# Eight dummy products of zeros ahead of the first QK pair, taken out

## The edit

The eight dummy products are taken out, and with them what served them alone: VectorE's memset of `x_lo`'s first half tile, TensorE's wait for it, VectorE's wait for the end of the dummies before it writes `x_lo` of tile 0, and the two semaphores. The `warm` helper stays, unused.

```diff
-        xl_zero, warm_done, xo_ok, g2_gm = sem("xl_zero"), sem("warm_done"), sem("xo_ok"), sem("g2_gm")
+        xo_ok, g2_gm = sem("xo_ok"), sem("g2_gm")
...
             pe.wait_ge(c0_in, 32)
             group_mean(7, mv1, 0, CT, g1_mean_in, 1, g1_mean)
-            pe.wait_ge(xl_zero, 1)
-            warm(2, 6, xl)
             group_var(7, gm, 0, CT, g1_var_in, 1, g1_var)
-            warm(6, 6, xl).then_inc(warm_done, 1)
...
-            vec.memset(xl[:, 0, half(0)], 0.0).then_inc(xl_zero, 1)
             vec.memset(ones_mean[:], 1.0 / (C * C)).then_inc(memsets, 1)
...
             for c in range(2):
                 dve.wait_ge(xh_a, c + 1)
                 step(x_norm(c))
-                if c == 0:
-                    dve.wait_ge(warm_done, 1)
                 vec.tensor_tensor(xl[:, c, :], xn[:, c, :], xh[:, c, :], ALU.subtract).then_inc(xl_d, 1)
```

## What the kernel has to compute

```python
# layer 0: per image, 1024 tokens of 512 channels
x   = group_norm(x, 32 groups) * gn1_scale + gn1_offset
q, k, v = split(w_qkv @ x + b_qkv)             # 8 heads of 64
att = softmax((q * s) @ (k * s).T); y = att @ v  # s = 64 ** -0.25
x   = x + group_norm(w_out @ y + b_out) * gn2_scale + gn2_offset
# layer 1
t = tokens(x)
t = t + linear_attention(rmsnorm(layernorm(t)))  # elu features, 8 heads, 4 kv heads
t = t + quantised_ffn(layernorm(t))              # sign(weight) matmul, rounded to sevenths
```

## Baseline

| | before |
|---|---|
| median of 3 runs | 389.03 us (388.94 to 389.14) |
| the profiled execution, slowest core (core 4), span | 387.3 us |
| its other cores | 367.2 to 387.3 us |
| TensorE busy | 351.6 us (91%) |
| VectorE busy | 244.9 us (63%) |
| ScalarE busy | 218.6 us (56%) |
| GpSimd busy | 207.6 us (54%) |

### Its profile

How to read it: one execution, slowest core, us unless ns; L and a number is a source line. 1 busy time by engine, 2 the same in 40 slices (tenths; PEclk the granted TensorE clock), 3 DMA queues, 4 the chain that set the end, 5 groups by cost and what they waited for, 6 DMA issues and landing times.

```text
span 387.3 us, 6991 instructions; the slowest of 8 cores (367.2 to 387.3 us)
## 1 busy us (share of the span) xinstructions
PE 351.6 (91%) x2949; PEld 186.1 (48%) x2949; DVE 244.9 (63%) x379; ACT 218.6 (56%) x271; POOL 207.6 (54%) x110
## 2 busy tenths in 40 slices
PE   0498999999999999999999999899579999999990
PEld 0133444444355666666665666554355444554550
DVE  2698477855355555555576645405678645889887
ACT  1263524365388888887888989804665412304372
POOL 2189539800098888888999999910341000203143
PEclk9987888888888888888999999999989999999997
DMA  7991880020003030302130110000000000000014
GB/s 177 297 314 49 217 270 1 2 54 1 0 2 74 11 72 14 71 14 58 27 83 4 30 29 2 2 2 0 2 0 0 3 0 3 0 2 0 2 54 162
DMA packets 8303, 20.34 MB, mean 53 GB/s; under 512 B 1616, under 2 KB 2000, under 8 KB 7632
## 3 DMA queue, kind: packets, MB, share of 16 engines
q1 hardware_dynamic: 8272, 19.90, 18.3%
HBM read 11.49 MB, written 2.10 MB: 35 GB/s over the span
## 4 chain that ended last, share of the span: by engine, by line
PE 45%; POOL 35%; DVE 11%; issue 3%; DMA 3%; ACT 2%; SPq 1%; POOLq 0%
POOL RP L875 34%; PE PS L297 12%; PE PS L299 11%; PE PS L298 11%; DMA colv<-in_cols 3%; PE PS L541 2%; PE PS L365 1%; DVE xn L944 1%; DVE R L1125 1%; PE PS L351 1%; DVE x_lo L978 1%; DVE R L1225 1%; DVE R L1228 1%; ACT R L661 1%; PE PS L625 1%
## 5 line engine op out<-in xcount | busy, mean ns | idle before, releaser
L875 POOL TENSOR_TENSOR RP<-RP 128x1024 f16<-128x1024 f32 x64 | 135.9, 2131 | 40.8 <-ACT RP L744 40.1
L997 DVE TENSOR_REDUCE mx<-PS 128x1 f32<-128x1024 f32 x64 | 78.4, 1225 | 50.1 <-PE PS L365 49.7
L740 ACT ACTIVATE RP<-PS 128x1024 f32<-128x1024 f32 x64 | 65.6, 1025 | 22.1 <-PE PS L416 18.0
L744 ACT ACTIVATE RP<-PS 128x1024 f16<-128x1024 f32 x64 | 65.1, 1018 | 0.0
L433 PE MATMUL PS<-V,RP 128*128 128x65 f16 x512 | 56.9, 198 | 2.8 <-POOL RP L875 2.8
L433 PEld LDWEIGHTS PS<-V,RP 128*128 128x128 f16 x512 | 49.6, 100 | 18.3 <-POOL RP L875 11.7
L435 PE MATMUL PS<-V,RP 128*128 128x64 f16 x512 | 56.7, 198 | 0.0
L437 PE MATMUL PS<-V,RP 128*128 128x65 f16 x512 | 56.5, 197 | 0.0
L435 PEld LDWEIGHTS PS<-V,RP 128*128 128x128 f16 x512 | 49.9, 100 | 6.1 <-issue 4.6
L416 PE MATMUL PS<-R 65*128 65x512 f16 x128 | 52.4, 410 | 0.0
L415 PE MATMUL PS<-R 128*128 128x512 f16 x128 | 52.2, 408 | 0.0
(11 more groups left out here) (191 smaller groups left out, 666.8 us busy)
## 6 DMA issues: line engine op xcount, KB each, us to landing
R<-R SPq DMA_DIRECT2D x48, 128.0 KB, 2.3
R<-in_w SPq DMA_DIRECT2D x1, 2048.0 KB, 14.9
out<-R SPq DMA_DIRECT2D x8, 256.0 KB, 2.0
xn<-in_xT SPq DMA_DIRECT2D x3, 512.0 KB, 7.7
RP<-in_w_pairs SPq DMA_DIRECT2D x3, 512.0 KB, 14.3
RP<-in_w_v SPq DMA_DIRECT2D x1, 1024.0 KB, 13.5
R<-in_w_ffn SPq DMA_DIRECT2D x1, 1024.0 KB, 18.7
R<-in_w_out SPq DMA_DIRECT2D x1, 1024.0 KB, 19.1
```

What stands on the lines that cost most here:

```text
L740: nc.scalar.activation(P32[:, g % 2, :], pair_bank(g % 2), ACT.Exp, bias=LNPS, scale=0.125 / (WS * WS)).then_inc(p32, 1)
L744: nc.scalar.activation(Ph[:, g % 3, :], pair_bank(g % 2), ACT.Exp, bias=LNPS, scale=0.125 / (WS * WS)).then_inc(phi, 1)
L875: nc.gpsimd.tensor_tensor(Pl[:, g % 3, :], P32[:, g % 2, :], Ph[:, g % 3, :], ALU.subtract).then_inc(plo, 1)
L997: vec.tensor_reduce(mx[:, h % 2, tt:tt + 1], PS[:, 6:8, :], AX.XY, ALU.max).then_inc(mx_red, 1)
```

## On the chip

New time over old: 0.9615, so faster.

| | before | changed |
|---|---|---|
| median | 388.99 us (4 runs, 388.94 to 389.14) | 374.39 us (4 runs, 373.00 to 374.88) |
| ratio | | 0.9615, 95% interval 0.9592 to 0.9639 |
| profiled execution, span of the slowest core | 387.3 us (core 4) | 372.1 us (core 3) |

The kernel is 14.6 us faster, where no difference was forecast. In some executions, of the kernel before and of the changed one alike, one or more pairs of cores have a stretch at a low clock late in the run that adds some 14 us, and the ratios leave those executions out.

A forecast was written before the change was run, and what follows sets the result against it. The prediction took the first 35 us to be bound by TensorE's waits for input and for VectorE's low half of the V weights. Its terms, +1.7 - 1.6 - 0.2 - 0.1 = -0.2 us, gave 388.9 us, range 388.3 to 389.9.

The forecast's parts named there:

- That the group averages and VectorE's chain do not wait for the dummies: Before the first QK pair: the second average waits for VectorE's gm, so removing dummies advances the chain 0.1 us at most.
- That the first products run at the low level and cost about 1.7 us: First QK pass: without dummies, eight or nine products run at the low clock level, each 0.2 us longer, 1.7 us.
- That idle time ahead of the third pass takes this in: TensorE's idle times of 0.15 and 1.48 us for the low half of x take in 1.6 us of the delay.
- That the fall of the clock to 0.50 behind that idle time may go, and give back up to 1.4 us: Last twelve products before V: 4.63 us in place of about 3.2; with idle time filled, up to 1.4 us back.
- That VectorE's `wv_lo` holds the V products where they were: At the V products: VectorE's second wv_lo ends at 34.38 us, about when V starts, so little of the gain counts.
- The sum of -0.2 us up to there: Net change at the start of the V products: +1.7 - 1.6 - 0.2 - 0.1 = -0.2 us.
- That the sum ends there: Behind the first V product: no term was given, so the -0.2 us stood for the whole kernel, 388.9 us.
- The strongest way to the other side: First pass: low clock through all sixteen products, 3.2 us less 1.6 us idle time, 390.6 us; slower was given 0.22.

## Afterwards

### Why the prediction of no difference was wrong

The prediction said 388.9 us, within 0.2% of before: near the change, TensorE would lose some 1.7 us because its first real products would run at the low clock level, and would win it back from idle time before the V products, and nothing behind that point would change. The kernel took 374.4 us in place of 389.0.

**The main cause.** The dummy products bring TensorE to its 2.4 GHz level by the time of the first real products, at about 19 us, or within about 1.5 us of them. Full-speed products on real data at that point bring the granted clock down to 0.81 on most cores, from about 23 to 184 us, and one such core is enough to make the kernel slow: 386 to 387 us in place of 367 to 369. Without the dummies the first real products run at the 1.2 GHz level until 21 to 24 us, and the 0.81 does not come. The number that shows it: with all instructions and waits of the kernel before in place and only the dummies narrowed from 512 to 8 columns, no pair of cores of 24 had the early 0.81 and the kernel took 371.4 to 372.7 us where it also had no low stretch late in the run, while the kernel before on the same chip had it on 26 of 28 pairs and took 389.7. With five zero dummies in place of eight, with which the first pass ran at the low level until 21 to 24 us as well, it was none of 16 pairs and 372.3 us. With all dummies but zeros in place of the high part of x in the first two passes, it was none of 16 and 370.8 us: the load of the real products is needed as well.

**Where the time lies.** On core 4 the first V product starts 0.45 us earlier than before, the first score product of the attention 8.5 us earlier, the last one 17.1 us earlier, and the rest takes the same 139 us. At a clock of 0.81 a 512-column product took 0.250 us, at 1.00 it takes 0.213. In the attention only part of that is gained, since at full clock GpSimd's subtraction of 2.13 us a unit sets the pace: its idle time in 60 us falls from 8.0 to 0.9 us.

**What the dummies were good for.** Where the 0.81 stays away, they are worth something. A core without it took 367.4 to 367.9 us in the median of each kernel that began its first pass at full speed, and 368.9 us in the changed kernel. On one chip the kernel with 23 zero dummies took 370.1 to 371.0 us and the changed kernel 372.6 to 373.9 us. Part of this is a wait of 0.8 to 2.1 us for the transfer of the first keys, which all eight cores of the changed kernel have and no core of the kernel before. It also came with five dummies, but not with dummies 8 columns wide, which made the first pass start as slowly; so why the transfer comes late is not settled. The gain of 14.6 us is what the absent 0.81 gives back, 18 to 19 us, less what is lost here, 3.5 us between the first V product and the attention on the slowest core.

**Step by step.**
- That the group averages and VectorE's chain do not wait for the dummies: right. On core 4 the first real product follows the second average by 3.75 us in both kernels.
- That the first products run at the low level and cost about 1.7 us: right in kind. The first pass took 5.05 us in place of 3.97 on core 4, 1.1 us more, and 5.94 us on core 3.
- That idle time ahead of the third pass takes this in: not on the core it was read from. On core 4 TensorE waited 1.63 us for the low half of x, as much as before; the delay went into the second pass, which took 3.62 us at a clock of 1.00 in place of 4.33 at 0.81. On cores without the 0.81 idle time did take it in: 2.5 to 2.7 us on cores 2 and 3 before, 0.6 to 1.7 us on the cores after.
- That the fall of the clock to 0.50 behind that idle time may go, and give back up to 1.4 us: it went, and the last twelve products took 2.76 us in place of 4.63. The reason given, that the idle time would be filled, was wrong, since TensorE still idled 1.63 us there. Cores 2 and 3 before had no such fall.
- That VectorE's `wv_lo` holds the V products where they were: right. TensorE waited 1.5 us for it, and V began 15.3 us after the first real product, in place of 15.4. The sum of -0.2 us up to there came out as -0.15 when counted from the first real product, and as -0.45 on the clock of the core. That it came out so close is in part luck, as the idle time was not what paid for it.
- That the sum ends there: this is the step that failed. All that lies behind the first V product was put at nothing, without a reason; there core 4 won 16.5 us. The prediction used the granted clock only for one brief fall to 0.50 behind an idle time. The 0.81 that core 4 showed for 160 us does not occur in it, though the 0.27 us that it read for a product of the second pass was a product at 0.81. Yet the profile of the kernel before held the warning: cores 2 and 3 ran the same program in 369.2 and 367.2 us at a mean clock of 0.98, the other six in 386 to 387 us at 0.91, and on those the 0.81 set in 3.9 to 5.2 us behind the first real product, which the dummies had brought to full speed or nearly so. A price of about 18 us lay in that view, and no rival was put on it.
- The strongest way to the other side, 390.6 us by a longer low level: the low level did last longer on some cores, where the first pass took up to 6.09 us, and V still began 15.3 us after the first real product. What the slow start may cost showed behind V, in the wait for the first keys.

**What stays open.** Which property of the early load brings the 0.81. It is not TensorE's busy time alone (with zeros in the first two passes it stayed away). It does not need zeros in the dummies: with x in them it still came on 35 of 48 pairs, with zeros on 48 of 48 in the otherwise same kernel. It is not full speed right behind zeros alone: with 21 zero dummies behind the second average, which put the first real product at 20.5 to 22.3 us, it came on 1 of 16 pairs, yet with 15, at 19.2 to 21.2 us, on 34 of 36. Those two ran on different chips, and the chips differ. That what counts is how close the real products start to the other engines' work on x, at about 18 us, was not tested; and it cannot explain why nearly the same kernel with x in the dummies had it on 2 of 16 pairs on one chip and 35 of 48 on another. One execution of the changed kernel took 413 us, with a pair of cores at a mean clock of 0.83; it was not profiled, and its cause is open.

### What to carry to other kernels

Before summing durations, look at the spans and clocks of all cores: where the same program takes 368 us on some and 387 on others at different clocks, that gap is a term of the forecast, and any change to when TensorE starts its first dense work can move it. Warming TensorE up was worth some 2 us here where the 0.81 stayed away, and on most cores it brought the 0.81 with it, for 18 to 19 us; so a warm-up is to be judged by the clocks of all cores, and not by the first products alone. A rate that changes from execution to execution needs more than four of them: the run with x in the dummies pointed the wrong way until it was repeated on another chip.

### What was not expected of the hardware

- The granted clock went to 0.81 some 3.4 to 5.7 us behind the first real product with zeros in the dummies (5.9 to 7.5 us with x in them), stayed there for about 160 us, and came back to 1.00 at 183 to 188 us with TensorE as busy as before.
- It did so by pairs of cores, not by die: 0 and 1 at 0.91 on average beside 2 and 3 at 0.98.
- A low stretch can also come late in the run: on 7 of 24 pairs of the kernel with narrow dummies, for 14 us more. In the one execution that was profiled it was a clock of 0.81 from 280 us on.
- Which share of pairs has it depends on the chip: for the kernel before 23 of 28, 26 of 28, 92 of 92 and 44 of 44 on four chips.
